# One load of eight expert numbers per body on TensorE, in place of one load per tile

**Trace summary.** How to read it: one execution, slowest core, us unless ns; L and a number is a source line. 1 busy time by engine, 2 the same in 40 slices (tenths; PEclk the granted TensorE clock), 3 DMA queues, 4 the chain that set the end, 5 groups by cost and what they waited for, 6 DMA issues and landing times. The chain is left out here.

```text
span 1028.2 us, 20497 instructions
## 1 busy us (share of the span) xinstructions
PE 830.2 (81%) x5585; PEld 608.7 (59%) x5586; DVE 550.7 (54%) x1205; ACT 477.6 (46%) x999; POOL 412.6 (40%) x520
## 2 busy tenths in 40 slices
PE   2698828457844998999999999995728999999994
PEld 1476627356732455556556565553716999899763
DVE  4378624111553898777777777763661111134265
ACT  1465622112211356676676766664312455555420
POOL 1554825727014861324333332221147740700374
PEclk9899959879985899999999999997559999999998
DMA  4930126447523432121321312100003666755222
GB/s 129 334 117 1 41 84 200 147 134 211 167 62 114 137 83 77 47 92 32 104 62 61 99 39 93 44 4 1 1 26 106 223 230 206 237 201 200 79 68 64
DMA packets 102078, 111.94 MB, mean 109 GB/s; under 512 B 12369, under 2 KB 70415, under 8 KB 102031
## 3 DMA queue, kind: packets, MB, share of 16 engines
q1 hardware_dynamic: 88654, 89.85, 27.4%
q0 software_dynamic: 8192, 16.79, 5.8%
q10 hardware_dynamic: 5184, 4.72, 1.4%
HBM read 41.06 MB, written 38.80 MB: 78 GB/s over the span
## 5 line engine op out<-in xcount | busy, mean ns | idle before, releaser
L1563 ACT ACTIVATE Pb<-ps,low 128x512 f32<-128x512 f32 x320 | 216.3, 688 | 132.6 <-PE ps L1662 88.2
L891 POOL DMA_INDIRECT YG<-yslots,slot x128 | 125.7, 982 | 151.8 <-DMA yslots<-yb 114.0
L1441 DVE TENSOR_REDUCE m<-ps 128x4 f32<-128x1024 f32 x128 | 156.0, 1220 | 53.1 <-PE ps L1639 35.3
L1662 PE MATMUL ps<-Q,KZ 128*128 128x128 f32 (+3 forms) x512 | 172.6, 398 | 4.7 <-ACT Pb L1563 4.0
L377 POOL DMA_INDIRECT xslots<-XN,slot x128 | 123.3, 963 | 86.4 <-DVE slot L368 46.4
L1365 POOL TENSOR_SCALAR_AFFINE_SELECT Pb<-Pb 128x512 f32<-128x512 f32 (+1 forms) x84 | 67.6, 804 | 191.4 <-ACT Pb L1563 190.8
L1662 PEld LDWEIGHTS ps<-Q,KZ 128*128 128x128 f32 x512 | 93.0, 192 | 81.9 <-ACT Pb L1563 55.8
L1208 PE MATMUL ps<-xT,wst 128*128 128x128 f32 x960 | 137.4, 281 | 1.4 <-DVE rk L331 0.9
L1060 ACT ACTIVATE hb<-ps,upb 128x128 f32<-128x128 f32 x320 | 91.2, 368 | 76.6 <-PE ps L1208 73.6
L1639 PE MATMUL ps<-KZ,Q 128*128 128x512 f32 x320 | 116.1, 442 | 12.2 <-DMA KZ<-terms 7.5
L1208 PEld LDWEIGHTS ps<-xT,wst 128*128 128x128 f32 x960 | 123.2, 196 | 3.2 <-issue 2.0
(11 more groups left out here) (253 smaller groups left out, 1199.0 us busy)
## 6 DMA issues: line engine op xcount, KB each, us to landing
wst<-up SPq DMA_DIRECT2D x80, 256.0 KB, 2.4
xt<-xslots SPq DMA_DIRECT2D x40, 256.0 KB
yslots<-yb SPq DMA_DIRECT2D x40, 256.0 KB, 2.5
terms<-high SPq DMA_DIRECT2D x32, 256.0 KB, 2.2
Q<-terms SPq DMA_DIRECT2D x128, 48.0 KB
KZ<-terms SPq DMA_DIRECT2D x128, 48.0 KB
wst<-w1T SPq DMA_DIRECT2D x44, 128.0 KB, 2.0
wst<-w1T ACTq DMA_DIRECT2D x36, 128.0 KB, 2.6
```

The costliest lines, as they stand in the source:

```text
L891: pool.indirect_dma_start(out=s.YG[:, TB * w + j, k, :], out_offset=None, in_=s.yslots[group][:, :], in_offset=bass.IndirectOffsetOnAxis(a ...
L1441: w = dve.tensor_reduce(top[:, :, (TB + 1, 3, TB, None, 1)[u]], ps.rearrange("p (t g k) -> p g t k", t=2, g=HG), AX.XY, ALU.max)
L1563: act.activation(Pb[:, NCH * (gg % 2) + c, :], bank(4 + c % 2), ACT.Exp, bias=s.low[:, :], scale=DH ** -0.5)\
L1662: w = pe.matmul(ps[:, col:col + T - kt * P], KZ[:, HG * gg + g, kt * P:kt * P + P], Q2[gg % 2][:, kt * P:T], start=True, stop=not masked)
```

**Timings so far.**

| what | value |
|---|---|
| time, median of 3 runs | 1027.96 us (1026.81 to 1033.52) |
| profiled execution: its own time / its span | 1029.91 us / 1028.2 us |
| TensorE matmuls busy | 830.2 us, 81% |
| VectorE / ScalarE / GpSimd busy | 550.7 / 477.6 / 412.6 us |
| second product, layer 0 (L1220, w2T): matmuls, busy, idle just before | 320, 57.6 us, 13.7 us |
| second product, layer 1 (L1220, down): matmuls, busy, idle just before | 640, 85.1 us, 0.1 us |
| first and last second product of layer 0 | at 154.7 and 295.6 us |
| first and last second product of layer 1 | at 805.1 and 960.8 us |

**Computes.**

```python
# layer 0: hidden size 256
logits = tokens @ router_w.T
topv, topi = jax.lax.top_k(logits, K)                  # K = 2
w = jax.nn.softmax(topv, axis=-1)
gate = jnp.zeros((T, n_experts)).at[jnp.arange(T)[:, None], topi].add(w)
for e in range(n_experts):
    h = jax.nn.gelu(tokens @ w1[e].T, approximate=False)
    y = h @ w2[e].T
    out = out + gate[:, e:e + 1] * y

# layer 1: hidden size 512, sigmoid scores
up = jnp.einsum('th,ehi->tei', xf, up_w) + up_b
hact = jax.nn.gelu(up, approximate=False)
eo = jnp.einsum('tei,eih->teh', hact, down_w) + down_b
combined = jnp.einsum('teh,te->th', eo * 0.1, w)
```

**Modification.** TensorE's body reads its eight expert numbers by one load before its first tile and keeps them in eight registers. `second` gets its number as an argument. ScalarE and SyncE still read theirs by `expert`, one number at a time.

```diff
+    def body_experts(eng, i):
+
+        _, values = nc.values_load_multi_w_load_instructions(s.te[0:1, bass.ds(BT * i, BT)], engines=[eng.engine],
+                                                             min_val=0, max_val=E - 1)
+        return values
+
     def expert(eng, i, t):
 
         return eng.value_load(s.te[0:1, bass.ds(BT * i + t, 1)], min_val=0, max_val=E - 1)
...
-            def second(i, t):
+            def second(i, t, e):
                 r = t // TB
-                e = expert(pe, i, t)
                 pe.wait_ge(gelu_done, BT * i + (t + 1 + RING))
...
             def body(i, more):
 
+                of_tile = body_experts(pe, i)
                 for t in range(BT):
...
-                    second(i, t)
+                    second(i, t, of_tile[t])
```

**Effect.** Run time went up by 1.8%.

The changed kernel takes 1047.42 us (median of 10 runs, 1042.74 to 1049.56); the kernel before 1028.02 us (10 runs beside it). The ratio is 1.0175, 95% interval 1.0149 to 1.0201: slower by 1.75%, outside the predicted range. The medians lie 19.4 us apart, the two profiled executions 15.7 us by their spans.

A forecast was written before the change was run, and what follows sets the result against it. It took TensorE to be bound by its sequencer in layer 0, with ScalarE limiting the gain to 0.26 us per tile: 24 tiles give 6 us, layer 1 nothing. Predicted 1022 us, 1013 to 1031 in 8 of 10 cases.

The forecast's parts named there:

- about 4.4 us of sequencer time per body goes: TensorE's expert-number reads, both MoE layers: eight reads of 0.63 us become one, saving about 4.4 us of sequencer time per body.
- The sum: TensorE's read per tile: load 0.307 us, two address operations of 0.151 us, bounds check 0.018 us, 0.63 us in all.
- Layer 1 hides it: Layer 1: sixteen matmuls per tile keep TensorE fed despite the reads, so no change expected, give or take 2 us.
- a head stall runs beside the fetch of the next input: Layer 1, head of each body: a stall there overlaps the next input's fetch, which TensorE awaits anyway.
- Layer 0 gains 6 us: Layer 0: six remaining bodies, four tiles each, gain 0.26 us per tile, 24 x 0.26 = 6 us.
- the 1.1 that ScalarE was expected to set: Layer 0: ScalarE needs near 2 us per pair of tiles, so about 1.1 us per tile expected, down from 1.36.
- nothing of the first group would be gained past the wait for the scatter: Layer 0: first four bodies end in 19.4 us of waiting for the second group's scatter, set by GpSimd.
- The way to slower: Body heads: load of eight costs 2.5 us, stalling TensorE 1.6 us in sixteen exposed bodies; about 1040 us; slower by over 1%: 0.07.

**Why the prediction was wrong.**

The main cause: the one load and the eight bounds checks behind it keep TensorE's sequencer busy for 3.0 to 3.7 us without a break at the head of each body, more than the 2.0 us of matmuls queued there in layer 1. TensorE idled 17.0 us at nine heads of that layer (1.9 us each), and its second products took 170.5 us in place of 155.7. With the change in layer 1 alone the ratio was 1.0200 (1.0157 to 1.0243), in layer 0 alone 0.9985 (0.9954 to 1.0016). With the burst kept at the head but without checks it was 0.9952 (0.9925 to 0.9979); with the burst cut in two, 0.9978 (0.9953 to 1.0002).

Point by point:

1. *"Eight reads become one, so about 4.4 us of sequencer time per body goes, if a load of eight costs little more than a load of one."* This is the step that failed: the head's read was put at about 0.6 us. The sum misread a row. Of a read's two register operations only one, of 0.04 us, forms the address; the one of 0.151 belongs to the bounds check, as it stays with every check after the change and is gone where the checks are left out. So a read was a load of 0.307, an address of 0.04 and a check of 0.151 + 0.018, 0.52 us by the rows and 0.78 us (median) from its first row to the next one behind it. Only the loads and the address operations were merged. The load of eight has a median of 0.942 us, and each number still has its own check. The checks start about 0.29 us apart in the trace, 2.3 us for eight, where the summed lengths of their rows (0.146 + 0.018) make 1.3: the time between rows counts too. The eight single reads of a body took 6.6 us (mean) from start to next start, spread over the body; the burst of load and checks took 3.0 to 3.7 us in one piece, where the forecast's main line had about 0.6.

2. *Layer 1 hides it: nothing there, give or take 2 us; a head stall runs beside the fetch of the next input.* Hidden were the reads one at a time: 0.1 us idle before the 640 matmuls of the second product. That says what the queue covers between two reads, not what it covers in one piece. This failed with it: layer 1 lost 16.8 us. The stall does run beside the fetch, but the wait for the fetch in layer 1 was 4.1 us in all, and no more could be absorbed. That much was: this wait is gone from the trace after. 17.0 - 4.1 = 12.9 us of idle, with slower restarts behind the stalls, make the 14.8 by which the second products took longer. A further 2.0 us went at the start of layer 1, before its first second product, where the burst of the first body held back the third tile's matmuls by 1.7 us.

3. *Layer 0 gains 6 us, in the 24 tiles of the second group behind the input wait.* The size was about right by luck, the sum behind it was not. From the transpose at the start of the second group to the last second product it took 81.5 us before (214.1 to 295.6) and 76.9 after (213.3 to 290.2), so 4.6 us were gained. But tiles ran at 0.89 us, not the 1.1 that ScalarE was expected to set; and each head then took back 2.5 us (25.1 us in ten). That nothing of the first group would be gained past the wait for the scatter held: the second group started 0.8 us earlier, no more than the layer's first transpose had come earlier (0.9), and the wait itself fell from 19.4 to 17.1 us.

4. *The gain of layer 0 lasts to the end*, which the forecast took without saying so. In the changed kernel it did not: the attention took 454.8 us in place of 450.4. The views below are windows of 50 us in it (busy us and count by engine, granted clock, DMA share, GB/s), before, then after.

```profile
350.00:400.00 50.00, 45.34 (x316) 26.61 (x315) 45.90 (x91) 28.39 (x44) 24.20 (x26) 0.97 0.28 80
400.00:450.00 50.00, 48.49 (x331) 28.97 (x331) 37.99 (x59) 36.58 (x60) 16.25 (x28) 1.00 0.26 81
```

```profile
350.00:400.00 50.00, 44.70 (x311) 26.28 (x308) 43.37 (x89) 28.23 (x43) 17.70 (x19) 0.93 0.22 59
400.00:450.00 50.00, 49.31 (x319) 29.75 (x319) 38.10 (x59) 35.14 (x56) 16.23 (x28) 0.97 0.25 80
```

The granted clock is lower by 0.04 and 0.03, worth about 3.5 us of full speed in 100 us. The profiles of the other runs go the same way: 0.97 and 1.00 with attention at 450.5 us when only layer 1 was changed, 0.93 and 1.00 with 452.0 us when only layer 0 was, 0.91 and 0.99 with 455.3 us when the load was cut in two. Without the checks the clock was 0.97 and 1.00, the attention took 448.8 us, and layer 0's gain, 6.9 us there, lasted. That the lower clock made the attention longer is thus only argued, from one execution of each kernel; why it was lower there was not tried.

5. *The way to slower: the load of eight costs as much as eight loads, 2.5 us, against 0.9 us of queued matmuls, stalls of 1.6 us, about 1040 us, with a chance of 7%.* This is in shape what happened, with other numbers: a load of eight that cost about three loads (0.942 us in the median), and a burst of over 3 us, made mostly of checks; 2.0 us queued in layer 1; stalls of 1.9 us. It should have had more than 7%: the rows before already had as many checks as loads, 160 of each.

The Trainium skill's page "DMA: Bandwidth & Descriptors", section "Latency and other measured facts", puts a floor of about 600 ns under a `tensor_load`. The trace doesn't agree for one number: 296 ns at least and 307 in the median on TensorE's queue, against 595 at least for eight, so the measurement decides. An estimate from that page's floor, 8 x 0.6 - 0.6 = 4.2 us of load time saved per body, is above the 8 x 0.307 - 0.942 = 1.5 us that the trace gives.

**What to carry to other kernels.**

Before work of a sequencer is gathered into one place, compare its unbroken length with the work queued on the engine at that place: the time from the last instruction that the sequencer sends to the end of that instruction on the engine. In layer 1 small pieces that each fitted under the queue cost nothing, and their sum in one piece cost what stuck out of it. Count what stays per item (here a bounds check of about 0.29 us for each number) apart from what is merged, and take the pace from the starts of the rows, not from their lengths; two bursts of four, or a burst without checks, lost none of the time here.

**What the runs showed of the hardware.**

- A load of eight numbers into TensorE's registers took 0.595 to 1.31 us (median 0.942) in the changed kernel, one of a single number 0.296 to 0.853 (median 0.307) in the kernel before.
- Bounds checks in a row started 0.28 to 0.34 us apart (mean 0.289, changed kernel), though the two rows of one add up to 0.164.
- TensorE's sequencer was 2.0 us ahead of its matmuls in layer 1 at the end of each of nine bodies, about 18 matmuls with their weight loads at 0.11 us each.
- After a head's 2.81 us of idle in layer 0 four matmuls took 1.06 us in place of 0.61, at about half the clock (a mean granted clock of 0.79 from 258 to 266 us, where the kernel before had 1.00):

```profile
260.45 1.22 PE L1214 MATMUL ps<-xT,wst 128*128 128x128 f32 x4 [2.81 <-issue]
261.46 1.06 PE L1225 MATMUL ps<-w2T,hb 128*128 x4
```
